# New step order on all engines and a new bank for each result, in a four-group graph network on eight cores

## The diff under test

Nothing but the two tables is changed. Every engine runs the same steps, with the same operations, tiles and semaphores, in another order, and each result may stand in another PSUM bank, in other company. By its description, VectorE's operations that read two tiles are laid apart in time from GpSimd's. In the loads, adjacency 0 and group 2 now come before the weights of the attention's values and of the tail. In the recurrence the order of groups within a round differs. At the end, the last step of group 3 stands elsewhere among the closing steps of groups 0 to 2. The diff below shows the loads, the end of each engine's list and the first banks.

```diff
     "sync": """
...
-        load_turned:0 load_qk_weights:0 load_qk_weights:0.1 load_attention_weights:0 load_turned:1 load_tail_weights:0
-        load_group:0 load_turned:2 load_gru_weights:0 load_adj:0 load_group:1 load_group:3 load_adj:1 load_group:2
-        load_turned:3 turn_state:0 load_adj:3 load_adj:2 turn_state:1 turn_state:2 turn_state:0.1 turn_state:1.1
...
+        load_turned:0 load_qk_weights:0 load_qk_weights:0.1 load_adj:0 load_turned:1 load_group:2 load_gru_weights:0
+        load_group:0 load_attention_weights:0 load_adj:1 load_group:1 load_tail_weights:0 load_adj:2 load_turned:2
+        load_turned:3 load_group:3 turn_state:0 turn_state:1 turn_state:0.1 turn_state:2 turn_state:1.1 turn_state:0.2
...
     "gpsimd": """
...
-        state_low:0.4 state_low:1.4 state_low:3.3 scale_rows:0 scale_rows:1 state_low:2.4 inverse_deviation:0.1
-        state_low:3.4 with_own_state:3 inverse_deviation:1.1 inverse_root_degree:3 inverse_deviation:0.2 scale_rows:2
-        inverse_deviation:2.1 inverse_deviation:1.2 scale_rows:3 last_residual:0 inverse_deviation:2.2 last_residual:1
...
+        state_low:3.1 state_low:1.3 scale_rows:0 without_diagonal:3 inverse_root_degree:2 state_low:2.3 state_low:3.2
+        scale_rows:1 state_low:0.4 state_low:1.4 with_own_state:3 inverse_root_degree:3 state_low:3.3 scale_rows:2
+        state_low:2.4 inverse_deviation:0.1 state_low:3.4 inverse_deviation:1.1 inverse_deviation:0.2 scale_rows:3
+        inverse_deviation:2.1 inverse_deviation:1.2 last_residual:0 inverse_deviation:3.1 last_residual:1
...
     "scalar": """
...
-        norm1:0 norm1:0.1 state_high:3.4 hidden_half:2.4 second_turned:0 reset_gate:2.4 update_gate:2.4 candidate:2.4
-        squared:0.2 sums_high:3.4 norm1:1 norm1:1.1 norm2:0 norm2:0.1 hidden_half:3.4 second_turned:1 reset_gate:3.4
-        sums_turned:0 norm1:2 norm1:2.1 dense_relu:0 squared:1.2 second_turned:2 dense_relu:0.1 update_gate:3.4
-        norm2:1 norm2:1.1 candidate:3.4 squared:2.2 sums_turned:1 squared:0.3 norm2:2 norm2:2.1 dense_relu:1
-        dense_relu:1.1 sums_turned:2 second_turned:3 squared:1.3 dense_relu:2 dense_relu:2.1 squared:3.2 squared:2.3
-        second_turned:3.1 sums_turned:3 dense_relu:3 dense_relu:3.1 squared:3.6 squared:3.3 sums_turned:3.1
...
+        sums_high:2.4 candidate:3.3 hidden_half:2.4 norm1:0 state_high:3.4 norm1:0.1 reset_gate:2.4 update_gate:2.4
+        second_turned:0 candidate:2.4 norm1:1 norm1:1.1 sums_high:3.4 squared:0.2 second_turned:1 hidden_half:3.4
+        norm2:0 norm2:0.1 reset_gate:3.4 update_gate:3.4 sums_turned:0 norm1:2 norm1:2.1 candidate:3.4 squared:1.2
+        dense_relu:0 second_turned:2 norm2:1 norm2:1.1 dense_relu:0.1 squared:2.2 sums_turned:1 norm2:2 norm2:2.1
+        dense_relu:1 dense_relu:1.1 second_turned:3 sums_turned:2 squared:3.2 squared:0.3 dense_relu:2 dense_relu:2.1
+        squared:1.3 sums_turned:3 second_turned:3.1 dense_relu:3 dense_relu:3.1 squared:3.6 squared:2.3 squared:3.3
+        sums_turned:3.1 dense_relu:3.2 dense_relu:3.3 squared:3.7
...
     "vector": """
...
-        sums_low:3.3 gated:1.4 add_gru:0 before_tanh:1.4 old_state:1.4 statistics:0.1 gated:3.3 renew:1.4
-        before_tanh:3.3 shifted:0.1 old_state:3.3 new_state:1.4 renew:3.3 new_state:3.3 sums_low:2.4 add_gru:1
-        statistics:1.1 gated:2.4 before_tanh:2.4 add_second:0 old_state:2.4 renew:2.4 shifted:1.1 new_state:2.4
-        sums_low:3.4 add_gru:2 statistics:2.1 shifted:2.1 add_second:1 gated:3.4 before_tanh:3.4 add_second:2
-        old_state:3.4 renew:3.4 add_last:0 new_state:3.4 add_gru:3 statistics:3.1 add_gru:3.1 statistics:3.5
-        norm1_last:3 add_last:1 norm1_last:3.1 add_second:3 add_last:2 norm2_last:3 add_second:3.1 add_last:3
-        norm2_last:3.1 norm_and_finish:3 add_last:3.1 norm_and_finish:3.1
...
+        gated:1.4 before_tanh:1.4 add_gru:0 old_state:1.4 sums_low:3.3 renew:1.4 statistics:0.1 new_state:1.4 gated:3.3
+        before_tanh:3.3 old_state:3.3 sums_low:2.4 renew:3.3 shifted:0.1 new_state:3.3 add_gru:1 statistics:1.1
+        gated:2.4 before_tanh:2.4 shifted:1.1 old_state:2.4 renew:2.4 add_second:0 new_state:2.4 sums_low:3.4 add_gru:2
+        statistics:2.1 gated:3.4 shifted:2.1 before_tanh:3.4 add_second:1 old_state:3.4 renew:3.4 make_ident16:0
+        new_state:3.4 add_gru:3 statistics:3.1 add_second:2 add_gru:3.1 statistics:3.5 norm1_last:3 norm1_last:3.1
+        add_last:0 add_second:3 norm2_last:3 add_last:1 add_second:3.1 add_last:2 add_last:3 norm2_last:3.1
+        norm_and_finish:3 add_last:3.1 norm_and_finish:3.1
...
     "tensor": """
...
-        input_z:0.4 neighbours:1.4 input_n:0.4 hidden_n:1.4 hidden_r:1.4 hidden_z:1.4 neighbours:3.3 input_r:1.4
-        input_z:1.4 turn_last:0 input_n:1.4 hidden_r:3.3 hidden_n:3.3 input_r:3.3 hidden_z:3.3 input_z:3.3 input_n:3.3
-        neighbours:2.4 hidden_r:2.4 hidden_n:2.4 hidden_z:2.4 turn_last:1 second_sums:0 input_r:2.4 input_z:2.4
-        input_n:2.4 second_dense:0 hidden_z:3.4 hidden_r:3.4 neighbours:3.4 hidden_n:3.4 warm_up:0.4 turn_last:2
-        input_r:3.4 second_sums:1 last_sums:0 input_z:3.4 second_dense:1 first_dense:0 first_dense:0.1 second_sums:2
-        input_n:3.4 second_dense:2 last_dense:0 last_sums:1 turn_last:3 first_dense:1 first_dense:1.1 turn_last:3.1
-        last_sums:2 last_dense:1 second_sums:3 first_dense:2 first_dense:2.1 second_dense:3 last_dense:2 warm_up:0.5
-        warm_up:0.6 second_sums:3.1 last_sums:3 second_dense:3.1 first_dense:3 first_dense:3.1 warm_up:0.7
-        last_dense:3 last_sums:3.1 warm_up:0.8 first_dense:3.2 first_dense:3.3 last_dense:3.1 warm_up:0.9
...
+        hidden_z:3.2 input_z:3.2 input_n:3.2 neighbours:0.4 hidden_z:0.4 hidden_n:0.4 neighbours:1.4 hidden_r:0.4
+        input_r:0.4 input_z:0.4 input_n:0.4 hidden_r:1.4 hidden_n:1.4 input_r:1.4 hidden_z:1.4 input_z:1.4 input_n:1.4
+        turn_last:0 hidden_r:3.3 neighbours:3.3 hidden_r:2.4 hidden_z:3.3 hidden_n:3.3 input_r:3.3 input_z:3.3
+        input_n:3.3 neighbours:2.4 turn_last:1 hidden_z:2.4 hidden_n:2.4 input_r:2.4 input_z:2.4 input_n:2.4
+        second_sums:0 hidden_z:3.4 hidden_r:3.4 second_dense:0 warm_up:0.4 neighbours:3.4 second_sums:1 turn_last:2
+        hidden_n:3.4 input_r:3.4 input_z:3.4 input_n:3.4 last_sums:0 second_dense:1 first_dense:0 first_dense:0.1
+        second_sums:2 turn_last:3 turn_last:3.1 second_dense:2 last_sums:1 last_dense:0 second_sums:3 first_dense:1
+        first_dense:1.1 last_sums:2 second_sums:3.1 second_dense:3 last_dense:1 first_dense:2 first_dense:2.1
+        last_sums:3 warm_up:0.5 warm_up:0.6 last_dense:2 first_dense:3 first_dense:3.1 second_dense:3.1 last_dense:3
+        warm_up:0.7 last_sums:3.1 warm_up:0.8 first_dense:3.2 first_dense:3.3 warm_up:0.9 last_dense:3.1
...
 BANKS = (
     """
-    warm:0 qk:0 s:0.1 warm:0.1 s:0.7 m:0.1 s:1.7 win:0.2 st:1.1 s:2 qk:2.3 y:0 o:1 h0:0 m:2.1 st:2.4 s:3.1 s:3.5 y:2
-    st:3 m:3.1 st:3.5 r:0.1 h0:3.1 warm:0.3 h:2.1 r:0.2 agg:2.2 h:3.1 agg:0.3 h:1.3 agg:3.2 agg:2.3 r:2.3 h:0.4 h:1.4
-    h:3.3 r:2.4 d2:0 agg:3.4 s2:1 d2:1 s2:2 d2:2 hs:1 hid:1 warm:0.7 warm:0.8 hid:3.3 y3:3.1
+    s:0.1 m:0 st:0.3 win:0.3 st:1.3 qk:2.2 s:2.3 s:2.7 m:2.1 st:2.6 s:3.3 m:3 oT:2.1 warm:0.2 agg:1 z:1 r:1.1 warm:0.3
+    agg:3 h:1.2 agg:2.2 i:2.2 i:1.3 agg:3.2 agg:1.4 h:1.4 r:2.4 agg:3.4 hT:3 hid:1 hid:3.1
     """,
     """
-    qk:0.1 s:0 st:0.2 qk:2 st:0.7 st:1 s:2.1 st:1.6 y:0.1 qk:3 st:2.2 s:3.3 h0:1 h0:1.1 st:3.2 h0:2.1 st:3.7 o:3.1
...
```

More of the change, by code:

```diff
@@ L72 @@
-        inverse_deviation:3.6 inverse_deviation:3.3 last_residual:3.1 inverse_deviation:3.7
+        make_column:0 make_consts:0 make_column:1 make_one_rows:0 make_blank:0 make_blank:0.1 without_diagonal:0
+        first_residual:0 weigh_in_place:0 make_column:2 weigh_in_place:0.1 weigh_in_place:0.2 weigh_in_place:0.3
+        inverse_root_degree:0 weigh_in_place:1 first_residual:1 weigh_in_place:1.1 make_column:3 first_residual:2
+        with_own_state:0 weigh_in_place:1.2 with_own_state:1 weigh_in_place:1.3 inverse_deviation:0
@@ new lines @@
+        inverse_deviation:0.4 weigh_in_place:2 weigh_in_place:2.1 weigh_in_place:2.2 weigh_in_place:2.3 state_low:0
+        inverse_deviation:1 inverse_deviation:1.4 state_low:1 first_residual:3 inverse_deviation:2 without_diagonal:1
+        weigh_in_place:3 weigh_in_place:3.1 state_low:0.1 inverse_deviation:2.4 weigh_in_place:3.2 weigh_in_place:3.3
+        state_low:2 state_low:1.1 inverse_deviation:3 state_low:0.2 inverse_deviation:3.4 state_low:2.1
+        without_diagonal:2 state_low:3 state_low:1.2 state_low:0.3 state_low:2.2 with_own_state:2 inverse_root_degree:1
@@ L83 @@
[L83 to L97, removed]
@@ new lines @@
+        input_weights:0.1 input_weights:0.2 raise_adj:1 keys:1.1 values:0 exps:0.4 exps:0.5 exps:0.6 input_weights:0.3
+        exps:0.7 heads_out:0 queries:2 exps:1 exps:1.1 exps:1.2 exps:1.3 input_weights:0.4 keys:2 heads_out:0.1
```

(115 more changed lines are left out.)

93 lines of the change are left out of this document (8 added, 85 removed).

## What the kernel has to compute

```python
def reference(x, adj, nodemask, ...):
    # L0: attention with 8 heads; scores + log(adjacency + 1e-6), softmax, Wo, bo
    # L1: five steps of message passing with a GRU cell:
        A = (adj != 0).astype(x.dtype)
        h = x
        for l in range(weight.shape[0]):
            m = jnp.einsum('bnd,de->bne', h, weight[l])
            agg = jnp.einsum('bij,bid->bjd', A, m)
            h = _gru_cell(agg, h, w_ih, w_hh, b_ih, b_hh)
    # L2: d_inv_sqrt * adj * d_inv_sqrt applied to x @ W.T + b
    # L3: relu(((1 + eps) * x + adj @ x) @ W1 + b1) @ W2 + b2
    x = _layernorm(x + _L0_gnn_ref(...), axis=-1)
    x = _layernorm(x + _L1_gnn_ref(...), axis=-1)
    x = _layernorm(x + _L2_gnn_ref(...), axis=-1)
    x = _layernorm(x + _L3_gnn_ref(...), axis=-1)
    return x
```

## Where the time went without the edit

| | before |
|---|---|
| time, median of 3 runs | 205.81 us (205.71 to 206.46) |
| the profiled execution: time, span of the slowest core | 206.18 us, 204.3 us |
| spans of the 8 cores | 202.2 to 204.3 us |
| TensorE busy | 190.2 us (93%) |
| VectorE busy | 163.2 us (80%) |
| ScalarE busy | 154.2 us (75%) |
| GpSimd busy | 99.5 us (49%) |
| chain that ended last | PE 71%, DVE 7%, ACT 7%, issue 6%, DMA 4%, POOL 3% |

### Its profile

How to read it: one execution, slowest core, us unless ns; L and a number is a source line. 1 busy time by engine, 2 the same in 40 slices (tenths; PEclk the granted TensorE clock), 3 DMA queues, 4 the chain that set the end, 5 groups by cost and what they waited for, 6 DMA issues and landing times.

```text
span 204.3 us, 4945 instructions; the slowest of 8 cores (202.2 to 204.3 us)
## 1 busy us (share of the span) xinstructions
PE 190.2 (93%) x1716; PEld 117.7 (58%) x1716; DVE 163.2 (80%) x376; ACT 154.2 (75%) x330; POOL 99.5 (49%) x126
## 2 busy tenths in 40 slices
PE   7999999999999999999999999999998799798861
PEld 2565567777777655565554454544554476676640
DVE  0279999989899898898979998999999965765231
ACT  2127487798968999789898979898869599955631
POOL 6000747572972679744324265136223742787631
PEclk9999999999999999999999999999999999999997
DMA  3739900100140233311562251425110600003110
GB/s 115 216 114 238 300 15 3 51 5 3 25 134 5 51 29 76 55 33 20 103 55 55 50 106 24 79 51 105 23 29 0 56 0 2 0 0 94 41 50 26
DMA packets 27975, 12.44 MB, mean 61 GB/s; under 512 B 21552, under 2 KB 26032, under 8 KB 27952
## 3 DMA queue, kind: packets, MB, share of 16 engines
q1 hardware_dynamic: 27952, 12.14, 27.2%
HBM read 5.85 MB, written 1.05 MB: 34 GB/s over the span
## 4 chain that ended last, share of the span: by engine, by line
PE 71%; DVE 7%; ACT 7%; issue 6%; DMA 4%; POOL 3%; POOLq 0%; DVEq 0%; ACTq 0%; SPq 0%
PE bank L1300 27%; PE bank L1236 9%; PE bank L1220 7%; PE bank L1176 6%; PE bank L1181 5%; DMA hn<-h 4%; PE bank L1269 4%; PE bank L1342 4%; PE bank L1388 3%; PE bank L1200 3%; ACT squares L772 2%; POOL h L671 2%; ACT w_in L691 2%; PE bank L1194 2%; PE bank L1380 2%
## 5 line engine op out<-in xcount | busy, mean ns | idle before, releaser
L1300 PE MATMUL bank<-agg,w_in 128*128 128x512 f16 x180 | 45.2, 379 | 0.0
L671 POOL TENSOR_TENSOR h<-hT,h 128x512 f16<-128x512 f32 x20 | 23.1, 1159 | 44.6 <-ACT h L796 44.4
L1300 PE MATMUL bank<-h,w_hh 128*128 128x512 f16 x180 | 44.8, 379 | 0.0
L666 POOL TENSOR_TENSOR e<-e,adj_eps 128x512 f32<-128x512 f32 x16 | 20.5, 1297 | 26.5 <-ACT adj_eps L709 16.4
L1300 PEld LDWEIGHTS bank<-h,w_hh 128*128 128x128 f16 x180 | 16.8, 98 | 17.8 <-DVE hT L1097 0.5
L1300 PEld LDWEIGHTS bank<-agg,w_in 128*128 128x128 f16 x180 | 16.5, 98 | 17.8 <-issue 2.7
L967 DVE TENSOR_REDUCE maxima<-bank 128x4 f32<-128x512 f32 x32 | 20.6, 680 | 1.9 <-PE bank L1236 1.9
L1077 DVE SCALAR_TENSOR_TENSOR bank<-bank,unscale,hn 128x512 f32<-128x512 f32 x20 | 15.1, 756 | 3.0 <-PE bank L1300 2.6
L1220 PE MATMUL bank<-xT,w_qk 128*128 128x512 f32 x32 | 16.8, 644 | 0.1
L827 ACT ACTIVATE hn<-bank,w_gru 128x512 f32<-128x512 f32 x20 | 13.6, 685 | 3.9 <-DVE bank L1077 3.7
L808 ACT ACTIVATE bank<-bank,b_half,half_unscale 128x512 f32<-128x512 f32 x20 | 14.9, 747 | 1.9 <-PE bank L1300 1.9
(11 more groups left out here) (130 smaller groups left out, 402.6 us busy)
## 6 DMA issues: line engine op xcount, KB each, us to landing
xT<-in_x_T SPq DMA_DIRECT2D x4, 256.0 KB, 3.1
x<-in_x SPq DMA_DIRECT2D x4, 256.0 KB, 7.4
adjT<-in_adj_T SPq DMA_DIRECT2D x4, 256.0 KB, 8.5
adj<-in_adj SPq DMA_DIRECT2D x4, 256.0 KB, 6.3
out<-x SPq DMA_DIRECT2D x3, 256.0 KB, 2.6
w_tail<-in_tail SPq DMA_DIRECT2D x1, 457.5 KB, 6.1
w_gru<-in_gru SPq DMA_DIRECT2D x1, 387.0 KB, 7.0
w_l<-in_L_weight_T SPq DMA_DIRECT2D x1, 320.0 KB, 5.2
```

The source lines that it names most:

```text
L666: pool.tensor_tensor(ev, ev, adj_eps[t % PAIR][:], ALU.mult).then_inc(prob_sb[1].sem, 1)
L671: pool.tensor_tensor(h16[t % LANES][:, 1, cols], hT[t][:, cols], h16[t % LANES][:, 0, cols], ALU.subtract).then_inc(hlo_sb[t], 1)
L1300: ins = pe.matmul(dst[:, 0:CW], w(a)[:, cols], state(b), start=(start and n == 0), stop=(stop and n == 2))
```

## Measured

Slower: a run takes 1.2% more time than it did.

| | before | after |
|---|---|---|
| time, median of 4 runs | 205.93 us (205.71 to 206.46) | 208.36 us (208.27 to 209.14) |
| ratio, 95% interval | | 1.0116 (1.0093 to 1.0138) |
| profiled execution: span of the slowest core | 204.3 us | 206.4 us |
| TensorE busy, VectorE busy | 190.2, 163.2 us | 190.3, 166.2 us |

The first row is the page after: TensorE does the same work in 2.1 us more of span, and VectorE's same 376 operations are busy 3.0 us longer.

What follows compares the result with a forecast made beforehand. TensorE was taken to bound the kernel, leaving only its idle time to win. A renewal 3 to 5 us earlier, less 1 to 2 us taken back, made 205.8 less about 2.6, or 203.2 us, range 199.8 to 207.0.

Steps and rivals of the forecast that it cites:

- Keeping VectorE's two-tile operations apart from GpSimd's brings little: VectorE beside GpSimd: little gain, as the state's renewal takes 687 ns, much as a one-bank reduction at 680 ns.
- Neighbour sums of group 3 come later, which costs nothing while TensorE has other work: In the middle, group 3's neighbour sums come some gate products later, at no cost while TensorE has other work.
- several short stalls as the strongest way to a slower kernel: Dense middle: banks or tiles free later, TensorE stalls add 2 to 4 us, tail gain lost, 207 us; slower: 0.28.
- The renewal of group 3 comes 3 to 5 us earlier: Group 3's last recurrence step: state renewal, at 177.07 us before, put 3 to 5 us earlier.
- Two residuals did go behind the renewal: Ahead of group 3's renewal: residuals of group 2 (1.13 us) and group 0 (0.68 us) were to move behind it.
- 1 to 2 us are taken back behind the renewal: Final stretch of 26.6 us, ScalarE full at 175 to 180 us: displaced work returns there, costing 1 to 2 us.
- the 2.6 of the sum: Whole kernel: net gain of about 2.6 us forecast, from 205.8 to 203.2 us.

## Review

### Why the prediction was wrong

**The main cause.** VectorE operations with two inputs in SBUF stood still while a GpSimd operation on 128x512 elements ran, in an order where TensorE soon waited for what VectorE had to do behind them. With GpSimd held back by one wait, so that the centring of the tail weights ran beside nothing, the kernel took 207.27 us instead of 208.36. With the shifts of the normalisations (minus the mean times the reciprocal deviation) also computed as a reduction, without that factor, it took 204.89 us, which is 0.9961 (0.9933 to 0.9988) of the kernel before. The 3.5 us between 208.36 and 204.89 us are the collisions and a late DMA together, waited for at 125 us, which all cores have with the one kernel and a single core with the other. The gaps of TensorE that are the collisions' own are 1.67 and 0.58 us. A third kernel, as free of collisions, with 22 more instructions at the start of TensorE's program and that late landing in five cores, took 206.25 us, 2.1 us below 208.36. By both, some 2 us are the collisions' own; this is an estimate. Whether the new order without collisions is faster than the kernel before (205.68 us) stays open, as 204.89 and 206.25 us lie on either side of it.

**"Keeping VectorE's two-tile operations apart from GpSimd's brings little" was the step that failed.** It compared the renewal of the state, 687 ns, with a reduction from a bank, 680 ns. The renewal has one input in PSUM and never stood still in either trace, so the comparison said nothing of the operations at stake. Those are few: two subtractions of the tail weights, 0.42 us each before, 1.40 and 1.49 us after, and three shifts of at most 0.16 us that took 0.97, 1.22 and 0.39 us. (Late in the tail, both kernels had a scaling of 0.74 us instead of 0.28, and the kernel before one of 1.29 us at 184 us.) I also took it from the description that the two engines' operations stood apart. In the trace they did not: GpSimd had waited 1.63 us for ScalarE before its two products from 24.34 us on, and these ran beside the centring. In the kernel before GpSimd was idle until 20.9 us, and the centring had ended at 20.1 us.

On what collides, the Trainium skill, "SBUF — State Buffer", section "Who interferes with whom", says that VectorE and GpSimd share one pair of SBUF ports as an exclusive lock: a VectorE operation with two SBUF inputs, beside a GpSimd operation that reads SBUF, or a tensor_scalar in a two-port mode, blocks or is blocked, while one with at most one SBUF input outside those modes is not, nor is a tensor_reduce. For GpSimd's operations on 128x512 elements this case's traces agree: the subtraction rewritten as tensor_scalar of 128x128 still took 1.2 to 1.3 us beside them, and the shift rewritten as a reduction took at most 0.16 us. Beside GpSimd's powers, which it takes for the deviations and the degrees, they do not, and there the measurement counts: with a power of 128x4 elements running from 69.86 to 70.86 us in the kernel before, a shift that started at 69.92 us took 0.16 us, and two of the rewritten subtractions took 0.28 and 0.27 us beside another.

**"Neighbour sums of group 3 come later, which costs nothing while TensorE has other work" and the dense middle.** The middle was said to stay full, with several short stalls as the strongest way to a slower kernel, at 207 us. That way is what happened, with gaps of 1.67, 0.32, 0.58 and 1.1 to 1.8 us; TensorE idled for 5.6 to 7.0 us up to 150 us where it had idled for 2.4 to 2.6. (In the first 20 us six of the eight cores idled 0.7 us less than before, so what was lost behind them is that much more.) The 1.67 and the 0.58 us are collisions; the 0.32 us stayed when none was left. That way was given the smaller chance, since its price was guessed and no operation named that could bring it. The 1.67 us comes from the centring. It stood at 18 to 20 us before; the new order puts it at 23 to 27 us, just ahead of the subtraction that TensorE's next score products wait for.

**"The renewal of group 3 comes 3 to 5 us earlier" held, measured from its neighbour sum**: 10.2 us behind it instead of 14.7. In the clock of the run it came only 1.4 us earlier, at 175.64 instead of 177.07 us, as the sum itself started some 3 to 4 us later. Two residuals did go behind the renewal, as foreseen, but a third, that of group 1 (1.13 us from 173.00 us), stands ahead of it in the new order.

**"1 to 2 us are taken back behind the renewal" was too small.** The stretch from the renewal to the end grew from 27.2 to 30.8 us, by 3.5 us. What the tail gained is best read from TensorE's idle time behind 150 us, 6.3 us before and 4.7 us after in most cores: 1.6 us, not the 2.6 of the sum (the middles of its two terms, 4 and 1.5, give 2.5). And the stretch behind the last product, 4.5 us before, took 4.9 to 5.1 us.

**What was not foreseen at all** is the gap at 125 us. There TensorE waits for a state turned by DMA, which lands after 4.6 to 5.2 us on all cores, not 3.1, with a load of program code beginning 2.2 us behind its issue. The gap is 1.1 us in the middle core and 1.75 us in the slowest. Twenty-two instructions more at the start of TensorE's program, in the kernel free of collisions, came with that late landing in five cores instead of one and with 1.36 us more. That the load delays the landing is inferred: all 56 late landings of five traces had one that began 0.5 to 2.9 us behind the issue, but so had 35 that were not late. In the step from 207.27 to 204.89 us only 0.58 us is a collision's gap by itself; most of the rest is this landing, which moved along with the timing. Which part of that follows from the shifts and which from where the code loads happened to fall can't be told apart by these runs. Both kernels without collisions leave the shifts' factor out, so their times hold for the order and not for the values.
